# Moving 125 rows between memory and SBUF as 112 rows and 13 rows

## The chip, the cores and the metric

The kernel runs on one core of one Trainium2 chip. The metric is the device time of one execution in microseconds (us); the median of three executions stands for a kernel. A profiled execution is a further one, with the hardware profiler on. Its span is the stretch that the profile covers.

## The reference

1250 nodes carry 1024 float32 features each (`x`), and 20000 directed edges carry a source, a destination and a weight. Four layers follow one another, each with a normalisation of the features in front and its result added to `x`:

```python
x = x + _L0_gnn_ref(_layernorm(x), edge_index, edge_weight, ...)   # encode, weighted sum over edges, decode
x = x + _L0_ffn_ref(_layernorm(x)[None], L0_ffn_rhs)[0]            # product of int8-rounded operands
x = x + _L1_gnn_ref(_layernorm(x), W1, b1, Wg, bg, src, dst)       # 4 rounds of tanh-weighted sums
x = x + _L1_ffn_ref(_layernorm(x)[None], W_r, W_k, W_v, mu_r, mu_k)[0]  # sigmoid gate, relu squared
return x
```

## The kernel before

**Tiles.** The 1250 nodes are cut into ten tiles of 125 rows (`TN = 125`), one row to a partition. The 20000 edges are laid out as 125 rows of 160. The embedding size of 500 is cut into four blocks of 125. What is cut along 1024 (the encoder weights, the integer operand `rhs`, `W1`, the feed-forward weights `W_ffn`) lies on 128 partitions instead.

**Engines.** One program is written for each engine, with semaphores between them. SyncE (SP) issues every load and store, in a written order, each on one DMA queue: a DMA adds 16 to its semaphore when it has landed, and whoever needs the data waits for that count. Where a buffer is used again SP first waits until it is free. An issue that finds the queue full holds SP up.

**Stages in order of time.**

- Up to 46 us: SP loads the edges (`src`, `dst`, `edge_w`, one semaphore `ld_edges`), four tiles of `x`, and the encoder weights. VectorE (DVE) waits for all three edge arrays, turns them into keys, and normalises the four tiles (`early_norm`, lines 483 to 499). GpSimd (POOL) reduces the edge extremes over the partitions (line 404). ScalarE (ACT) writes zeros over the matrices (line 932), takes the roots (line 927) and copies the transposed tiles.
- 46 to 268 us: 160 chunks of 125 edges are counted into matrices by TensorE (PE) and DVE, with the dense products of the encoder between them. Tiles 4 to 9 of `x`, `conv` and `lin` are loaded meanwhile.
- 268 to 356 us: the sum over edges (PE, line 1319). `wdec`, `bdec`, `rhs` and the first five tiles of `x` once more (`x_staged`, 2500 KB) are loaded.
- 356 to 558 us: decoding, integer product and graph input. The other five tiles of `x` and `rhs` are loaded again, then `W1`, `b1` and the rows of `Wg`.
- 558 to 862 us: four rounds of the second graph layer.
- 862 to 1247 us: the feed-forward layer, in two halves of five tiles. PE works through 48 blocks of weights of 512 KB; each is loaded by SP (line 371).
- The stores: `store(half, d0, d1)` writes the columns of blocks `d0` to `d1` of one half. SP comes to the stores only after the last load of weights. There are four: the first half whole (2500 KB), then the second half in blocks 0 to 3 (1250 KB), 4 and 5, and 6 and 7 (625 KB each). Each of these waits until DVE has added the products to `X` (line 866, semaphore `y_out`), and the program ends when all four have landed (line 83 of the profile is SP's wait at the end).

Of the kernel before, what the change touches and what calls it, by code (L numbers as in the profile page):

```python
# [26 lines left out]
TN = 125  # L27
# [36 lines left out]
MIX_AT = {5: (0, 1, 2, 3), 6: (4, 5, 6), 7: (7,)}  # L64
STORES = [(0, 4), (4, 6), (6, 8)]
ARENA = 52360
SPLIT = 35744


# [11 lines left out]
def build(nc, x, src, dst, edge_w, wenc_t, benc, wdec_t, bdec, conv, lin_t, rhs, W1, b1, Wg, bg,  # L81
          W_ffn, mu_r, mu_k, out):
    with ExitStack() as ctx:
# [219 lines left out]
        NM = STEPS * PARTS  # L303
        part_list = [(g, t0, cnt, s) for g, (t0, cnt) in enumerate(GROUPS) for s in range(NT)]

        block = ctx.enter_context(nc.Block())


        @block.sync
        def _(sp):  # L310
            sp.dma_start(e_int[:, 0, :], src).then_inc(ld_edges, 16)
            sp.dma_start(e_int[:, 1, :], dst).then_inc(ld_edges, 16)
            sp.dma_start(e_w, edge_w).then_inc(ld_edges, 16)
            for t in range(EARLY):
                sp.dma_start(xin[t], x_t[:, t, :]).then_inc(ld_x[t], 16)
            sp.dma_start(wenc, wenc_t.rearrange("(k p) m -> p k m", p=128)).then_inc(ld_enc, 16)
            sp.dma_start(benc_c[0:TN, :], benc).then_inc(ld_enc, 16)
            for t in range(EARLY, NT):
                sp.wait_ge(ln_out, t - 3 if t < EARLY + 2 else t - 1)
                sp.dma_start(xin[t % 2], x_t[:, t, :]).then_inc(ld_x[t % 2], 16)  # L320
            sp.dma_start(bg_row[0:TN, :], bg.partition_broadcast(TN)).then_inc(ld_small, 16)
            sp.dma_start(mu[:, 0, :], mu_r).then_inc(ld_small, 16)
            sp.dma_start(mu[:, 1, :], mu_k).then_inc(ld_small, 16)

            sp.wait_ge(ln_out, NT)
            sp.dma_start(convw, conv.rearrange("(k p) m -> p k m", p=TN)).then_inc(ld_conv, 16)
            sp.wait_ge(mm, ENC)
            sp.dma_start(linw, lin_t.rearrange("(k p) m -> p k m", p=TN)).then_inc(ld_lin, 16)
            sp.wait_ge(mm, ENC + CONV)
            for k in range(2):  # L330
                sp.dma_start(raw1[k], rhs_t[:, k, :]).then_inc(ld_raw1[k], 16)
            sp.wait_ge(mm, LATER)
            sp.dma_start(wdec, wdec_t.rearrange("(k p) m -> p k m", p=TN)).then_inc(ld_dec, 16)
            sp.wait_ge(edges_done, 1)
            sp.dma_start(bdec_row, bdec.partition_broadcast(TN)).then_inc(ld_bdec, 16)
            for k in range(2, KD):
                sp.wait_ge(rmax, k - 1)
                sp.dma_start(raw1[k % 2], rhs_t[:, k, :]).then_inc(ld_raw1[k % 2], 16)
            sp.wait_ge(counts_set, NT + 1)
            sp.dma_start(x_staged, x_t[:, 0:STAGED, :]).then_inc(ld_staged, 16)  # L340
            sp.wait_ge(mm, NG)
            for k in range(2):
                sp.dma_start(raw2[k], rhs_t[:, k, :]).then_inc(ld_raw2[k], 16)
            for k in range(KD):
                if k >= 2:
                    sp.wait_ge(rq, k - 1)
                    sp.dma_start(raw2[k % 2], rhs_t[:, k, :]).then_inc(ld_raw2[k % 2], 16)
                if k < NT - STAGED:
                    t = STAGED + k
                    sp.dma_start(X[:, t, :], x_t[:, t, :]).then_inc(ld_X[k], 16)  # L350
            sp.wait_ge(dec_mm, 2 * NT)
            sp.dma_start(w1, W1.rearrange("(k p) m -> p k m", p=128)).then_inc(ld_w1, 16)
            sp.wait_ge(q_turned, NT)
            sp.dma_start(b1_row, b1.partition_broadcast(TN)).then_inc(ld_b1, 16)
            sp.wait_ge(xb_ready, NT)
            sp.dma_start(wg_row[0], Wg[0].partition_broadcast(TN)).then_inc(ld_wg[0], 16)
            sp.wait_ge(int_scaled, 2 * NT)
            sp.dma_start(wg_row[1], Wg[1].partition_broadcast(TN)).then_inc(ld_wg[1], 16)

            sp.wait_ge(g0_out, NT)  # L360
            for b in range(2):
                sp.dma_start(w_raw[b][:], W_ffn[b]).then_inc(ld_block[b], 16)
            for k in range(2, STEPS):
                sp.wait_ge(dots, 2 * NT * (k - 1))
                sp.dma_start(wg_row[k % 2], Wg[k].partition_broadcast(TN)).then_inc(ld_wg[k % 2], 16)

            def load_weights(half, first):
                with sp.Fori(first, BLOCKS - 1, 2) as i:
                    for b in range(2):
                        sp.wait_ge(w_lo_set, half * BLOCKS + i + b - 1)  # L370
                        sp.dma_start(w_raw[b][:], W_ffn[bass.ds(i + b, 1)].rearrange("a p m -> p (a m)")
                                     ).then_inc(ld_block[b], 16)

            def store(half, d0, d1):
                sp.wait_ge(y_out, 2 * (half * KD + d1))
                nodes, columns = slice(half * HT, (half + 1) * HT), slice(d0 * 128, d1 * 128)
                sp.dma_start(out_t[:, nodes, columns], X[:, nodes, columns]).then_inc(stored, 16)

            load_weights(0, 2)
            load_weights(1, 0)  # L380
            store(0, 0, KD)
            for d0, d1 in STORES:
                store(1, d0, d1)
            sp.wait_ge(stored, 16 * (1 + len(STORES)))


        @block.gpsimd
        def _(pool):
# [39 lines left out]
                xt = x_staged[:, t, :] if t < STAGED else X[:, t, :]  # L428
                pool.tensor_tensor(xt, xt, bdec_row, ALU.add).then_inc(xb_ready, 1)

            pool.wait_ge(ld_bdec, 16)
            pool.wait_ge(ld_staged, 16)
            for t in range(STAGED):
                add_bias(t)
            pool.wait_ge(rscale, 2)
            for k in range(KD):
                pool.wait_ge(ld_raw2[k % 2], 16 * (k // 2 + 1))
                pool.tensor_tensor(raw2[k % 2], raw2[k % 2], inv_row, ALU.mult).then_inc(rmul, 1)
                if k < NT - STAGED:
                    pool.wait_ge(ld_X[k], 16)  # L440
                    add_bias(STAGED + k)

            with pool.Fori(0, NT) as t:
# [37 lines left out]
        def _(dve):  # L481
# [26 lines left out]
                ins.then_inc(prep, 1)  # L508
                dve.wait_ge(prep, count[0])

            dve.wait_ge(ld_edges, 48)
            then(dve.tensor_copy(e_f, e_int))
            then(dve.tensor_copy(extremes[:, 0, :], e_f[:, 1, :]))
            then(dve.tensor_scalar(extremes[:, 1, :], e_f[:, 1, :], -1.0, None, ALU.mult))
# [14 lines left out]


            def early_norm(t):
                dve.wait_ge(ld_x[t], 16)
                stats(xin[t], t)
                if t >= 2:
                    dve.wait_ge(turned, 2 * t - 2)
                normalise(y[t % 2], xin[t])
# [79 lines left out]
            for c in range(CH + SLOTS - 1):  # L616
                if c < CH:
                    hots(c, c % SLOTS)
                i = c - SLOTS + 1
                if i >= 0:  # L620
                    if i % STARTS == 0:
                        starts = windows_of(i, min(STARTS, CH - i))
                    if i == 0:
                        dve.wait_ge(matrices_zero, 2 * NT * PADN // ZERO)
                    add_chunk(starts[i % STARTS], i % SLOTS, i, first=(i == 0))
                for t, at_chunk in LN_AT.items():
                    if c == at_chunk:
                        dve.wait_ge(ld_x[t % 2], 16 * (t // 2))
                        variance(xin[t % 2], t)
                    if c == at_chunk + 1:  # L630
                        inverse_deviation(t)
                        dve.wait_ge(turned, 2 * t)
                        normalise(y[0], xin[t % 2])
# [101 lines left out]
            def graph_input(t):  # L735

                if t == 0:
                    dve.wait_ge(ld_wg[0], 16)
                    dve.wait_ge(ld_b1, 16)
                dve.wait_ge(g0_mm, t + 1)  # L740
                dve.tensor_tensor(state[:, t, :], bank(4), b1_row, ALU.add).then_inc(g0_out, 1)
                dve.wait_ge(g0_out, t + 1)
                dve.wait_ge(x2_ready, 2 * min(t + 3, NT))
                dve.wait_ge(dots, 2 * t)
                dot_products(state[:, t, :], 0, t)
# [39 lines left out]
            def next_inputs(k, g):  # L785
                t0, cnt = GROUPS[g]
                if k + 1 < STEPS:
                    dve.wait_ge(ld_wg[(k + 1) % 2], 16 * ((k + 1) // 2 + 1))
                    for t in range(t0, t0 + cnt):
                        next_dots(k, t)  # L790
                    bias_and_diag(k + 1, t0, cnt)
# [415 lines left out]
        def _(pe):  # L1207
# [39 lines left out]
            def dense_product(i):  # L1247
# [14 lines left out]
                else:  # L1262
                    j, k = divmod(i - ENC * KD, MB)
                    n = ENC + j
                    if j == 0 and k == 0:
                        pe.wait_ge(ld_conv, 16)
                        pe.wait_ge(mm_out, ENC)
                    elif k == 0:
                        pe.wait_ge(mm_out, n - 2)
# [2 lines left out]
                                         start=(k == 0), stop=(k == MB - 1))  # L1272
                    else:
                        if j == CONV and k == 0:
                            pe.wait_ge(ld_lin, 16)
                        g, m = divmod(j - CONV, MB)
                        c0, cn = COLS[g]
                        last = pe.matmul(bank(n % 3, cn), linw[:, k, m * TN:(m + 1) * TN], hT[:, k, c0:c0 + cn],
# [53 lines left out]
                                        qtile[t % 2][:, f * 128:(f + 1) * 128], identb[0:TN, 0:TN])  # L1332
                last.then_inc(q_turned, 1)

            pe.wait_ge(ld_dec, 16)
            pe.wait_ge(hout_set, 3 * MB)
            for t in range(NT):
                for h in range(2):
# [213 lines left out]
```

## Time and profile before

| | |
|---|---|
| median of 3 executions | 1264.51 us (1263.94 to 1265.29) |
| profiled execution, own time | 1264.99 us |
| its span | 1263.2 us |
| PE busy | 1152.6 us, 91% of the span |
| DVE, ACT, POOL busy | 61%, 43%, 35% |
| bytes moved by the DMA queue of SP | 60.18 MB |
| DMA rate over the span | 48 GB/s |

The table says that PE is busy nearly all the time and that the DMA engines are idle most of it. A share of the span is an average over stages: what a transfer is worth is read where something waits for it.

### The profile page before, as it was taken

How to read it: one execution, taken by the hardware profiler on the slowest of the kernel's cores; microseconds unless marked ns; L12 is line 12 of the kernel's file. 1: busy time of each engine (PE TensorE's matmuls, PEld its weight loads, DVE VectorE, ACT ScalarE, POOL GpSimd, SP SyncE). 2: the span in 40 equal slices, each digit the busy share in tenths (PEclk: the TensorE clock that was granted, in tenths of full speed). 3: DMA queues.
4: the chain of work that ended last, by engine and by line, in shares of the span. 5: the costliest groups of instructions: out<-in, count | busy, mean ns of one | idle time of the engine just before them, and what ended most of it. 6: DMA issues, size and time to landing. Idle time of an engine off the chain costs nothing. (4 is left out here: it accounts for less than half of the span.)

```text
span 1263.2 us, 17028 instructions
## 1 busy us (share of the span) xinstructions
PE 1152.6 (91%) x5732; PEld 873.3 (69%) x5732; DVE 773.4 (61%) x1457; ACT 544.9 (43%) x1034; POOL 439.7 (35%) x391
## 2 busy tenths in 40 slices
PE   1579999999999899979989999897899999999994
PEld 1345655655544455547867788675899998999994
DVE  4567877853546777777787988956542356532221
ACT  7566666632027611044463444534543325433210
POOL 0113333363065101144555455664133332333330
PEclk9999999999999999989999999898799999999997
DMA  5110000023223200010000000100122221222223
GB/s 147 43 47 33 2 32 8 28 74 109 82 86 112 83 25 0 13 53 1 1 17 1 0 0 0 33 0 1 34 67 84 66 67 53 82 84 67 84 93 120
DMA packets 19692, 60.98 MB, mean 48 GB/s; under 512 B 1764, under 2 KB 5413, under 8 KB 19629
## 3 DMA queue, kind: packets, MB, share of 16 engines
q1 hardware_dynamic: 19629, 60.18, 14.4%
q8 instruction: 34, 0.56, 0.2%
q14 instruction: 29, 0.24, 0.1%
HBM read 55.06 MB, written 5.12 MB: 48 GB/s over the span
## 5 line engine op out<-in xcount | busy, mean ns | idle before, releaser
L1461 PE MATMUL ps<-x_hi,w_hi 128*128 128x314 f32 (+1 forms) x768 | 240.9, 314 | 7.6 <-DVE x_lo L850 7.4
L1461 PE MATMUL ps<-x_hi,w_lo 128*128 128x314 f32 (+1 forms) x768 | 237.7, 309 | 0.0
L1461 PE MATMUL ps<-x_lo,w_hi 128*128 128x314 f32 (+1 forms) x768 | 237.6, 309 | 0.0
L451 POOL TENSOR_TENSOR m_lo<-m_scratch,m_hi 125x500 fp32r<-125x500 f32 (+1 forms) x120 | 154.4, 1295 | 140.1 <-ACT m_hi L1071 138.8
L456 POOL TENSOR_TENSOR w_lo<-w_raw,w_hi 128x1024 fp32r<-128x1024 f32 x48 | 115.4, 2404 | 242.3 <-ACT w_hi L1062 242.3
L1425 PE MATMUL ps<-g_hi,m_hi 125*125 125x512 f32 x400 | 163.1, 408 | 17.2 <-POOL m_lo L451 12.4
L1425 PE MATMUL ps<-g_lo,m_hi 125*125 125x512 f32 x400 | 160.9, 402 | 0.0
L1425 PE MATMUL ps<-g_hi,m_lo 125*125 125x512 f32 x400 | 160.6, 401 | 0.0
L760 DVE TENSOR_TENSOR m_scratch<-m_scratch,arena_low 125x500 f32<-125x500 f32 (+1 forms) x120 | 132.0, 1120 | 39.3 <-ACT m_scratch L1096 39.2
L1461 PEld LDWEIGHTS ps<-x_hi,w_hi 128*128 128x128 f32 x768 | 146.6, 191 | 10.8 <-DVE x_lo L850 5.5
L1461 PEld LDWEIGHTS ps<-x_lo,w_hi 128*128 128x128 f32 x768 | 147.2, 192 | 0.0
L1461 PEld LDWEIGHTS ps<-x_hi,w_lo 128*128 128x128 f32 x768 | 147.0, 191 | 0.0
L1071 ACT ACTIVATE m_hi<-m_scratch 125x500 fp32r<-125x500 f32 (+1 forms) x120 | 66.2, 552 | 160.4 <-PE ps L1425 81.3
L956 ACT ACTIVATE arena_high<-arena_high 125x125 bf16<-125x125 bf16 x320 | 108.9, 393 | 51.3 <-DVE arena_high L557 49.1
L574 DVE TENSOR_TENSOR arena_low<-ps,arena_low 125x440 f32 x160 | 98.6, 616 | 49.3 <-PE ps L1244 41.4
L412 POOL TENSOR_TENSOR arena_high<-arena_high 125x125 bf16<-125x125 bf16 x160 | 63.7, 399 | 185.8 <-DVE arena_high L557 155.2
L1242 PEld LDWEIGHTS ps<-arena_high 125*125 125x125 bf16 x480 | 59.1, 140 | 85.0 <-issue 71.8
L1425 PEld LDWEIGHTS ps<-g_hi,m_hi 125*125 125x125 f32 x400 | 76.0, 190 | 38.7 <-issue 8.1
L1242 PE MATMUL ps<-arena_high 125*125 125x220 bf16 x480 | 73.6, 263 | 20.3 <-POOL arena_high L412 8.6
L1425 PEld LDWEIGHTS ps<-g_hi,m_lo 125*125 125x125 f32 x400 | 76.0, 190 | 19.9
L1425 PEld LDWEIGHTS ps<-g_lo,m_hi 125*125 125x125 f32 x400 | 76.2, 191 | 18.6
L1258 PE MATMUL ps<-arena_low,arena_high 128*125 128x416 f32 (+1 forms) x192 | 85.8, 540 | 0.0
(156 smaller groups left out, 1835.0 us busy)
## 6 DMA issues: line engine op xcount, KB each, us to landing
w_raw<-in_W_ffn SPq DMA_DIRECT2D x48, 512.0 KB, 3.5
arena_high<-in_x SPq DMA_DIRECT2D x10, 500.0 KB
arena_high<-in_rhs SPq DMA_DIRECT2D x8, 512.0 KB, 4.3
arena_low<-in_rhs SPq DMA_DIRECT2D x8, 512.0 KB, 3.5
arena_low<-in_x SPq DMA_DIRECT2D x1, 2500.0 KB
arena_low<-in_x SPq DMA_DIRECT2D x5, 500.0 KB
out_x<-arena_low SPq DMA_DIRECT2D x1, 2500.0 KB
arena_high<-in_W SPq DMA_DIRECT2D x1, 2048.0 KB, 9.0
```

Source lines behind the costliest of these rows:

```text
L412: pool.tensor_tensor(lo_hot[b][:, 2, 0:TN], lo_hot[b][:, 3, 0:TN], w_part[:, 2, bass.ds(c + b, 1)].to_broadcast([TN, TN]), ALU.mult).then_ ...
L451: pool.tensor_tensor(m_lo[0:TN, p % RING, m], m_scratch[0:TN, p % RING, m], m_hi[0:TN, p % RING, m].bitcast(F32), ALU.subtract).then_inc(l ...
L456: pool.tensor_tensor(w_lo[b][:], w_raw[b][:], w_hi[b][:].bitcast(F32), ALU.subtract).then_inc(w_lo_set, 1)
L574: dve.tensor_tensor(window, bank(4 + b, 2 * NT * W).rearrange("p (a w) -> p a w", w=W), window, ALU.add).then_inc(chunk_added, 1)
L760: dve.tensor_tensor(m, m, counts16[:, s, t0 * TN:(t0 + cnt) * TN], ALU.mult).then_inc(m_set, 1)
L956: last = act.activation(lo_hot[b][:, p, 0:TN], lo_hot[b][:, 3, 0:TN], ACT.Copy, scale=w_part[:, p, bass.ds(c, 1)])
L1071: act.activation(m_hi[0:TN, p % RING, m], m_scratch[0:TN, p % RING, m], ACT.Copy).then_inc(hi_set, 1)
L1242: pe.matmul(bank(4 + b, NT * W), lo_hot[b][:, p, 0:TN], win_hot[b], start=(p == 0), stop=(p == 2), skip_group_check=True)
L1258: last = pe.matmul(bank(n % 3, cn), wenc[:, k, m * TN:(m + 1) * TN], xlnT[:, k, c0:c0 + cn], start=(k == 0), stop=(k == KD - 1))
L1425: last = pe.matmul(bank(t % 5), lhs[0:TN, slot, m], rhs_s[0:TN, s, :], start=(s == 0 and i == 0), stop=(s == NT - 1 and i == 2))
L1461: last = pe.matmul(bank(2 * b + g, cn, 128), lhs[b][:, w], rhs_s[operand][:, k, c0:c0 + cn], start=(k == 0 and j == 0), stop=(k == KD - 1 ...
```

## The change

Each load and store of 125 rows becomes two DMAs, of rows 0 to 111 and of rows 112 to 124, one issued right behind the other on SP, by a helper `move_rows`. Both add 16 to the semaphore that the one DMA had, so every wait for such a load asks for twice the count (`LANDED = 32`). 32 DMAs of 125 rows are split; loads of 128 rows (`wenc`, `rhs`, `W1`, `W_ffn`) and the small `benc` and `bg` stay as they are. No other engine's instructions change but for the counts they wait for.

```diff
+ROWS = [(0, 112), (112, TN)]
+LANDED = 16 * len(ROWS)
...
+        def move_rows(sp, to, of, landed):
+            for a, b in ROWS:
+                sp.dma_start(to[a:b], of[a:b]).then_inc(landed, 16)
...
-            sp.dma_start(e_int[:, 0, :], src).then_inc(ld_edges, 16)
-            sp.dma_start(e_int[:, 1, :], dst).then_inc(ld_edges, 16)
-            sp.dma_start(e_w, edge_w).then_inc(ld_edges, 16)
+            move_rows(sp, e_int[:, 0, :], src, ld_edges)
+            move_rows(sp, e_int[:, 1, :], dst, ld_edges)
+            move_rows(sp, e_w, edge_w, ld_edges)
             for t in range(EARLY):
-                sp.dma_start(xin[t], x_t[:, t, :]).then_inc(ld_x[t], 16)
+                move_rows(sp, xin[t], x_t[:, t, :], ld_x[t])
...
-            sp.dma_start(wdec, wdec_t.rearrange("(k p) m -> p k m", p=TN)).then_inc(ld_dec, 16)
+            move_rows(sp, wdec, wdec_t.rearrange("(k p) m -> p k m", p=TN), ld_dec)
...
-            sp.dma_start(x_staged, x_t[:, 0:STAGED, :]).then_inc(ld_staged, 16)
+            move_rows(sp, x_staged, x_t[:, 0:STAGED, :], ld_staged)
...
             def store(half, d0, d1):
                 sp.wait_ge(y_out, 2 * (half * KD + d1))
                 nodes, columns = slice(half * HT, (half + 1) * HT), slice(d0 * 128, d1 * 128)
-                sp.dma_start(out_t[:, nodes, columns], X[:, nodes, columns]).then_inc(stored, 16)
+                move_rows(sp, out_t[:, nodes, columns], X[:, nodes, columns], stored)
...
-            sp.wait_ge(stored, 16 * (1 + len(STORES)))
+            sp.wait_ge(stored, LANDED * (1 + len(STORES)))
...
-            dve.wait_ge(ld_edges, 48)
+            dve.wait_ge(ld_edges, 3 * LANDED)
```

The order on SP at the program's start, before the change (a name like arena_high is the part of SBUF written to, in_src the input read, and the last column is rows by elements):

```order
L311 DMA arena_high<-in_src 125x160
L312 DMA arena_high<-in_dst 125x160
L313 DMA arena_high<-in_edge_w 125x160
L315 DMA arena_high<-in_x 125x1024 x4
L316 DMA arena_high<-in_wenc_t 128x8x500
L317 DMA benc_c<-in_benc 125x4
```

The same place in the changed kernel, where all split DMAs have the helper's line 310:

```order
L310 DMA arena_high<-in_src 112x160
L310 DMA arena_high<-in_src 13x160
L310 DMA arena_high<-in_dst 112x160
L310 DMA arena_high<-in_dst 13x160
L310 DMA arena_high<-in_edge_w 112x160
L310 DMA arena_high<-in_edge_w 13x160
L310 DMA arena_high<-in_x 112x1024
L310 DMA arena_high<-in_x 13x1024
...
L322 DMA arena_high<-in_wenc_t 128x8x500
L323 DMA benc_c<-in_benc 125x4
```

DVE's first work waits for six DMAs there instead of three, and the first tile of `x` is behind six instead of three.

The order on SP at the program's end, before the change: the loop over the weights ends, and the four stores follow.

```order
L371 DMA w_raw_56<-in_W_ffn 128x1024
L368 REGISTER_ALU
L368 COMPARE_AND_BRANCH
L377 DMA out_x<-arena_low 125x5x1024
L377 DMA out_x<-arena_low 125x5x512
L377 DMA out_x<-arena_low 125x5x256 x2
```

The same place in the changed kernel:

```order
L374 REGISTER_ALU
L374 COMPARE_AND_BRANCH
L310 DMA out_x<-arena_low 112x5x1024
L310 DMA out_x<-arena_low 13x5x1024
L310 DMA out_x<-arena_low 112x5x512
L310 DMA out_x<-arena_low 13x5x512
L310 DMA out_x<-arena_low 112x5x256
L310 DMA out_x<-arena_low 13x5x256
...
L85 UNCONDITIONAL_BRANCH
```

Four stores have become eight; their places behind the last load of weights and behind their own waits are the same.

## Rows read from the trace of the kernel before

**Rows 1.** The page: busy time, share of the span and instructions of each engine.

```profile
PE 1152.6 (91%) x5732; PEld 873.3 (69%) x5732; DVE 773.4 (61%) x1457; ACT 544.9 (43%) x1034; POOL 439.7 (35%) x391
```

**Rows 2.** Windows: length, busy time by engine (instructions), clock, DMA share, GB/s.

```profile
0.00:46.00 46.00, 7.94 (x34) 6.45 (x35) 19.47 (x61) 32.43 (x42) 3.77 (x18) 1.00 0.40 117
...
268.00:356.00 88.00, 86.90 (x262) 46.92 (x260) 37.18 (x36) 10.36 (x11) 38.41 (x14) 1.00 0.28 95
...
1072.00:1247.00 175.00, 173.16 (x1197) 172.80 (x1196) 58.35 (x88) 54.78 (x89) 55.09 (x23) 0.99 0.26 86
1247.00:1263.20 16.20, 0.00 (x0) 0.00 (x0) 0.14 (x1) 0.00 (x0) 0.00 (x0) 0.59 0.30 110
```

**Rows 3.** SP's own waits from 1236 us on: total, times, longest.

```profile
SPq L377 <- DVE arena_low L866: 13.0, 2, 9.8
SPq L83 <- DMA out_x<-arena_low: 10.7, 1, 10.7
```

**Rows 4.** Timeline of SP, first issues and stores: start, duration, instruction.

```profile
0.74 0.39 SPq L311 DMA_DIRECT2D arena_high<-in_src  x1
...
1.89 1.81 SPq L315 DMA_DIRECT2D arena_high<-in_x  x4
...
1218.19 0.32 SPq L377 DMA_DIRECT2D out_x<-arena_low  x1
...
1222.88 5.15 SPq L377 DMA_DIRECT2D out_x<-arena_low  x1
...
1237.85 6.14 SPq L377 DMA_DIRECT2D out_x<-arena_low  x1
...
1247.17 4.89 SPq L377 DMA_DIRECT2D out_x<-arena_low  x1
```

**Rows 5.** Timeline, the last work of DVE.

```profile
1246.26 0.88 DVE L866 TENSOR_TENSOR arena_low<-arena_low,ps 125x512 f32<-125x512 f32 x2 [0.97 <-PE ps L1483]
```

**Rows 6.** Windows with loads of 125 rows, of 128 rows, and with stores.

```profile
21.00:36.00 15.00, 4.26 (x20) 3.49 (x19) 5.62 (x14) 9.64 (x12) 0.00 (x0) 1.00 0.32 128
...
221.00:223.00 2.00, 2.00 (x13) 1.25 (x12) 1.70 (x6) 0.81 (x3) 0.40 (x1) 1.00 1.00 410
...
1222.90:1237.80 14.90, 14.90 (x108) 14.90 (x107) 3.69 (x8) 1.06 (x1) 4.44 (x2) 1.00 0.33 132
...
1247.20:1261.00 13.80, 0.00 (x0) 0.00 (x0) 0.00 (x0) 0.00 (x0) 0.00 (x0) 0.60 0.34 123
```

**Rows 7.** DMA issues: count, KB each, median us from issue to landing.

```profile
w_raw<-in_W_ffn SPq DMA_DIRECT2D x48, 512.0 KB, 3.5
```

**Rows 8.** Timeline of the first 46 us: DVE, ACT and POOL.

```profile
4.83 0.33 DVE L512 CAST arena_high<-arena_high 125x320 f32<-125x320 int32 x1 [4.69 <-DMA arena_high<-in_edge_w]
...
10.21 0.69 DVE L483 BATCH_NORM_STATS2 st<-arena_high 125x6 f32<-125x512 f32 x1 [0.63 <-DMA arena_high<-in_x]
...
11.83 0.29 ACT L927 ACTIVATE std<-mv,eps 125x1 f32<-125x1 f32 x1 [0.37 <-DVE mv L486]
...
13.43 1.26 POOL L404 PARTITION_ALL_REDUCE arena_high<-arena_high  x1 [10.63 <-issue]
...
19.20 0.28 ACT L927 ACTIVATE std<-mv,eps 125x1 f32<-125x1 f32 x1
...
45.25 1.45 POOL L412 TENSOR_TENSOR arena_high<-arena_high 125x125 bf16<-125x125 bf16 x4 [30.56 <-issue]
```

**Rows 9.** Waits over the span: the two longest for DMA.

```profile
POOL arena_low L429 <- DMA arena_low<-in_x: 35.6, 5, 28.5
...
ACT arena_high L1002 <- DMA arena_high<-in_rhs: 31.5, 6, 22.1
```

**Rows 10.** PE's waits from 262 to 362 us, in full.

```profile
PE ps L1342 <- DVE arena_low L647: 0.8, 1, 0.8
PE ps L1319 <- ACT arena_low L972: 0.7, 1, 0.7
```

**Rows 11.** DMA queues: packets, MB, share of 16 engines.

```profile
q8 instruction: 34, 0.56, 0.2%
```

More of the change, by code:

```diff
@@ L319, in _ @@
                 sp.wait_ge(ln_out, t - 3 if t < EARLY + 2 else t - 1)
-                sp.dma_start(xin[t % 2], x_t[:, t, :]).then_inc(ld_x[t % 2], 16)
+                move_rows(sp, xin[t % 2], x_t[:, t, :], ld_x[t % 2])
             sp.dma_start(bg_row[0:TN, :], bg.partition_broadcast(TN)).then_inc(ld_small, 16)
@@ L325, in _ @@
             sp.wait_ge(ln_out, NT)
-            sp.dma_start(convw, conv.rearrange("(k p) m -> p k m", p=TN)).then_inc(ld_conv, 16)
+            move_rows(sp, convw, conv.rearrange("(k p) m -> p k m", p=TN), ld_conv)
             sp.wait_ge(mm, ENC)
-            sp.dma_start(linw, lin_t.rearrange("(k p) m -> p k m", p=TN)).then_inc(ld_lin, 16)
+            move_rows(sp, linw, lin_t.rearrange("(k p) m -> p k m", p=TN), ld_lin)
             sp.wait_ge(mm, ENC + CONV)
@@ L332, in _ @@
             sp.wait_ge(mm, LATER)
-            sp.dma_start(wdec, wdec_t.rearrange("(k p) m -> p k m", p=TN)).then_inc(ld_dec, 16)
+            move_rows(sp, wdec, wdec_t.rearrange("(k p) m -> p k m", p=TN), ld_dec)
             sp.wait_ge(edges_done, 1)
-            sp.dma_start(bdec_row, bdec.partition_broadcast(TN)).then_inc(ld_bdec, 16)
+            move_rows(sp, bdec_row, bdec.partition_broadcast(TN), ld_bdec)
             for k in range(2, KD):
@@ L349, in _ @@
                     t = STAGED + k
-                    sp.dma_start(X[:, t, :], x_t[:, t, :]).then_inc(ld_X[k], 16)
+                    move_rows(sp, X[:, t, :], x_t[:, t, :], ld_X[k])
             sp.wait_ge(dec_mm, 2 * NT)
@@ L353, in _ @@
             sp.wait_ge(q_turned, NT)
-            sp.dma_start(b1_row, b1.partition_broadcast(TN)).then_inc(ld_b1, 16)
+            move_rows(sp, b1_row, b1.partition_broadcast(TN), ld_b1)
             sp.wait_ge(xb_ready, NT)
-            sp.dma_start(wg_row[0], Wg[0].partition_broadcast(TN)).then_inc(ld_wg[0], 16)
+            move_rows(sp, wg_row[0], Wg[0].partition_broadcast(TN), ld_wg[0])
             sp.wait_ge(int_scaled, 2 * NT)
-            sp.dma_start(wg_row[1], Wg[1].partition_broadcast(TN)).then_inc(ld_wg[1], 16)
+            move_rows(sp, wg_row[1], Wg[1].partition_broadcast(TN), ld_wg[1])
             sp.wait_ge(g0_out, NT)
@@ L364, in _ @@
                 sp.wait_ge(dots, 2 * NT * (k - 1))
-                sp.dma_start(wg_row[k % 2], Wg[k].partition_broadcast(TN)).then_inc(ld_wg[k % 2], 16)
+                move_rows(sp, wg_row[k % 2], Wg[k].partition_broadcast(TN), ld_wg[k % 2])
             def load_weights(half, first):
@@ L429, in add_bias @@
                 pool.tensor_tensor(xt, xt, bdec_row, ALU.add).then_inc(xb_ready, 1)
-            pool.wait_ge(ld_bdec, 16)
-            pool.wait_ge(ld_staged, 16)
+            pool.wait_ge(ld_bdec, LANDED)
+            pool.wait_ge(ld_staged, LANDED)
             for t in range(STAGED):
@@ L439, in _ @@
                 if k < NT - STAGED:
-                    pool.wait_ge(ld_X[k], 16)
+                    pool.wait_ge(ld_X[k], LANDED)
                     add_bias(STAGED + k)
@@ L531, in early_norm @@
             def early_norm(t):
-                dve.wait_ge(ld_x[t], 16)
+                dve.wait_ge(ld_x[t], LANDED)
                 stats(xin[t], t)
@@ L627, in _ @@
                     if c == at_chunk:
-                        dve.wait_ge(ld_x[t % 2], 16 * (t // 2))
+                        dve.wait_ge(ld_x[t % 2], LANDED * (t // 2))
                         variance(xin[t % 2], t)
@@ L737, in graph_input @@
                 if t == 0:
-                    dve.wait_ge(ld_wg[0], 16)
-                    dve.wait_ge(ld_b1, 16)
+                    dve.wait_ge(ld_wg[0], LANDED)
+                    dve.wait_ge(ld_b1, LANDED)
                 dve.wait_ge(g0_mm, t + 1)
@@ L787, in next_inputs @@
                 if k + 1 < STEPS:
-                    dve.wait_ge(ld_wg[(k + 1) % 2], 16 * ((k + 1) // 2 + 1))
+                    dve.wait_ge(ld_wg[(k + 1) % 2], LANDED * ((k + 1) // 2 + 1))
                     for t in range(t0, t0 + cnt):
@@ L1265, in dense_product @@
                     if j == 0 and k == 0:
-                        pe.wait_ge(ld_conv, 16)
+                        pe.wait_ge(ld_conv, LANDED)
                         pe.wait_ge(mm_out, ENC)
@@ L1274, in dense_product @@
                         if j == CONV and k == 0:
-                            pe.wait_ge(ld_lin, 16)
+                            pe.wait_ge(ld_lin, LANDED)
                         g, m = divmod(j - CONV, MB)
@@ L1333, in turn_q @@
                 last.then_inc(q_turned, 1)
-            pe.wait_ge(ld_dec, 16)
+            pe.wait_ge(ld_dec, LANDED)
             pe.wait_ge(hout_set, 3 * MB)
```

## The prediction

> **What bounds the kernel now.** I read the page first. PE is busy 91% of the span [rows 1], so nothing that only moves bytes should matter, unless some stage waits for bytes. The windows by stage say which do not. From 268 to 356 us PE is busy 86.90 of 88 us, from 1072 to 1247 us 173.16 of 175; but in the last 16.2 us no engine computes, while the DMA engines are 0.30 busy [rows 2]. In the first 46 us PE works 7.94 us, and ACT, with 32.43, is the busiest [rows 2]. So two stages are left for a change of loads and stores: the end and the start.
>
> The end is read from the timeline of SP and the waits. DVE's last add starts at 1246.26 and takes 0.88 us, to 1247.14 [rows 5]. SP issues the fourth store at 1247.17, but the issue takes 4.89 us, as the two stores before it took 5.15 and 6.14 [rows 4], where an unhindered issue takes 0.39 [rows 4]: the queue is full. At 1252.06 SP starts its last wait, 10.7 us for the stores to land [rows 3], to 1262.8; the span ends 0.4 us later, at 1263.2. So 16.0 us lie between the last add and the end.
>
> Why so long? The fourth store is 640,000 bytes, 5.2 us at the 123 GB/s that run from 1247.2 to 1261 us [rows 6]. But 13.8 us at that rate are 1.70 MB: 1.06 MB of earlier stores were still queued when the last began. SP reaches the stores only after its last load, the rate is 132 GB/s while PE still works [rows 6], and 5.12 MB need 40 us of it.
>
> What sets the rate is the DMA share. Stores of 125 rows keep 0.33 and 0.34 of the 16 engines busy, loads of 125 rows 0.32 at 128 GB/s, a load of 128 rows 1.00 at 410 GB/s [rows 6]. 0.32 is 5 engines of 16, and 5 is the largest number up to 16 that divides 125; 16 divides 128. I infer that rows are dealt in equal shares. If so, 112 rows (16 times 7) go to 16 engines, and 13 rows to 13. No row shows 112 or 13 rows. The Trainium skill, page "DMA: Bandwidth & Descriptors", section "Why a DMA increments its semaphore by 16 and not by 1", has that rule for the number of engines; the shares of 125 and 128 rows agree with it.
>
> **The change part by part.**
>
> *The end.* Nearest rows for the new rate: 410 GB/s for 128 rows (loads, 4 KB pieces), or the stores' own 123 GB/s on 5 engines times 16/5, 394. Both bounds count: no better than 410, no worse than the present 123. I take 390, since in the old rows stores go as fast as loads on the same five engines [rows 6]. Two conditions follow. First, the backlog: 4.48 MB of stores precede the last, and from the first store's issue at 1218.19 to the last one's at 1247.17 [rows 4] there are 29 us, so any rate above 155 GB/s has them landed in time. At 390 each earlier store is done long before the next is allowed to start (1237.85 and 1247.17 are waits for DVE, 9.8 us the longest [rows 3]). Second, the last store alone: a weight load of 524,288 bytes on 128 rows lands 3.5 us after its issue [rows 7]; 1.3 us of that are bytes at 390 to 410 GB/s, so 2.2 us do not depend on size. The last store has 640,000 bytes: 1.65 us. Its second part is issued 0.4 us after the first (an issue takes 0.39 [rows 4]). So it lands at 1247.17 + 2.2 + 1.65 + 0.4 = 1251.4, and with the 0.4 us after the wait the span ends at 1251.8 instead of 1263.2: 11.4 us gained. If the second issue hides under the first part's bytes, 11.8. At half the rate the store takes 3.3 us: 9.8 us gained. At the old rate nothing.
>
> *The start.* DVE's first work waits 4.69 us for three edge arrays [rows 8]. An issue takes about 0.38 us (0.74 to 1.89 us for three) [rows 4]; six end at about 3.0 instead of 1.89. The transfer of 240,000 bytes took up to 1.9 us at 128 GB/s and shrinks to 0.6. With the fixed 2.2 us from above the last pair lands at 5.2 at the latest, 0.5 us later than now; if the present landing was set by the bytes, at 4.4, 0.3 earlier. I take 0. Then the first tile of `x`: DVE waits 0.63 us for it [rows 8]; its two parts are issued by 3.8 us and are there by 7.4 (3.8 plus 3.5), so this wait goes. Behind it ACT waited only 0.37 us for DVE before its first root at 11.83; the later roots, as at 19.20, follow without a wait, since ACT writes zeros until then [rows 8]. So at most 0.37 us is passed on. POOL's reduction at 13.43 and its first product at 45.25 come after 10.63 and 30.56 us of idling for nothing that the profile shows [rows 8]; they may not move with either. I count 0.2 us gained, between 0.4 gained and 0.5 lost.
>
> *The middle.* 32 DMAs become 64, so SP spends 32 times 0.38 to 0.45 us (1.81 us for four [rows 4]), about 13 us, on issues that lie in its long waits. Loads of 125 rows land about three times sooner. The two longest DMA waits show what this frees: POOL 28.5 us for five tiles of `x` (2.56 MB, 20 us at 128 GB/s, 6.3 at 410), ACT 22.1 us for `rhs`, which queues behind `wdec` [rows 9]. Both lie between 268 and 356 us, where PE computes without a break: its only waits are 0.8 and 0.7 us, for DVE and ACT [rows 10]. What is late next is PE itself, so I count 0. If that cover were gone, up to 28.5 us would count; but PE would have to be done 28 us sooner. From 356 us on POOL's adds start earlier and meet other work of DVE: 0.5 us either way.
>
> The Trainium skill speaks against splitting: the page "DMA: Bandwidth & Descriptors", section "Rules for kernel authors", advises against two transfers to disjoint halves of the partitions, as both use the same 16 engines anyway. By that rule the sum would be 0 with some issue time lost. The shares above (0.33 against 1.00) show that here the one transfer does not use 16, so the rule's reason is missing.
>
> *Sum.* 11.4 + 0.2 + 0 = 11.6 us off the profiled execution's 1264.99: 1253.4. That execution lies 0.5 us above the median of 1264.51, so I predict **1252.8** us.
>
> **The rivals.**
>
> *Spread, but slower per engine (10%).* Sixteen engines may share something that five don't: ports into SBUF, or the memory's write side. For it: no row has a store on 16 engines. Against it: loads reach 410. At half the rate the time is 1254.4; at 155 GB/s, just before the backlog returns, the last store takes 4.1 us: 1255.3. The Trainium skill, page "SBUF — State Buffer", section "Door 1: The DMA port swizzle", has groups of four partitions that share ports with those 32 further; by it runs of seven rows would sometimes meet on one port, and the time would lie between the forecast and 1254.4. No row here shows it.
>
> *Something small lost in the middle (3%).* A granted clock that falls in another place, or POOL and DVE meeting more often: 1.5 to 4 us, so 1254.5 to 1257. The three executions before differ by 1.35 us.
>
> *More gained (5%).* If the first chunks begin earlier or a wait after 356 us shortens: 1250 to 1251.5.
>
> *The change does not do it (5%).* If 112 rows still go to five engines or fewer, as 125 do, the end stays, and each piece adds an issue: 1264.5 to 1265.5. For it: no row with 112. Against it: 128 rows do spread.
>
> *Slower (2%).* Instruction code comes through the same DMA engines: 34 packets [rows 11], one in 37 us. A burst on five engines leaves eleven free for it; bursts on all sixteen do not. The large loads and stores (`x_staged` 2.56 MB, `wdec`, `conv`, `lin` together 4.0 MB, stores 5.12 MB) are 29 us of bursts at 410 GB/s, the longest 6.3. A fetch caught in one could hold PE for what is left of the burst. It decides when more than 11.6 us are lost, two of the longest bursts in full; three (18.9) would give 1252.8 + 18.9 = 1271.7. Against it: between 1072 and 1247 us the weight loads fill all engines again and again, and PE still works 173.16 of 175 us [rows 2].
>
> **How the numbers follow.** My forecast, 1251.5 to 1254.2, has 75%; with the slower store (10%), the larger gain (5%) and a part of the small loss the range of 1250.6 to 1256.2 holds a good 8 in 10; beyond it lie the cases without spreading and the slower one. A measurement of this kernel can tell about 0.2%, 2.5 us, from no change. Faster by more: 75 + 10 + 5 + 3 = 93%. Within: 4%, most of the case without spreading. Slower: 3%, the rest of it and the burst.
>
> **What the profile would show.** Right: the DMA share near 1.0 in the loads and stores that were 0.32 to 0.34; SP's store issues at 0.3 to 0.5 us; gaps without DMA between the stores; the last wait of SP about 3.5 us instead of 10.7, with the last add still near 1247; POOL's 28.5 us wait shorter, with PE's stage from 268 to 356 us as long as before. Wrong: a share of 0.33 in the stores; a last add that moves by more than 1 us either way; a last store that lands more than 6 us after its issue.

## The result and the profile after

| | before | after |
|---|---|---|
| median | 1264.22 us (1263.6 to 1265.29, 4 executions) | 1256.18 us (1253.42 to 1256.71, 4 executions) |
| profiled execution | 1264.99 us, span 1263.2 | 1253.42 us, span 1251.6 |

The ratio is 0.9935, with a 95% interval of 0.9923 to 0.9948. The forecast was 1252.8 us, with a range of 1250.6 to 1256.2. The profiled execution came out at the forecast's own sum, 1253.4; but it is the fastest of its four, and the median lies 3.4 us above the forecast, 0.02 us inside the range. Both facts need an explanation.

In the changed kernel a line behind the helper has a number that is 6 higher than before. All split DMAs have the helper's line 310, and SP waits at the end in line 85.

The windows of the changed kernel, by stage (columns as in [rows 2]):

```profile
0.00:46.00 46.00, 8.22 (x35) 6.73 (x36) 19.28 (x61) 32.31 (x42) 4.04 (x18) 1.00 0.41 117
...
268.00:356.00 88.00, 87.22 (x263) 47.13 (x262) 43.58 (x35) 8.53 (x9) 41.28 (x15) 1.00 0.37 100
356.00:436.00 80.00, 73.34 (x228) 32.84 (x227) 53.85 (x94) 48.09 (x51) 31.30 (x13) 0.98 0.25 76
...
1072.00:1247.00 175.00, 173.31 (x1197) 172.96 (x1197) 58.32 (x87) 54.75 (x89) 55.06 (x23) 0.99 0.31 92
1247.00:1251.60 4.60, 0.00 (x0) 0.00 (x0) 0.30 (x2) 0.00 (x0) 0.00 (x0) 0.84 0.48 139
```

Against [rows 2], the stretch without computing at the end is 4.6 us instead of 16.2. PE's stages from 268 and from 1072 us are as full as before. The decoding, from 356 us, is new in this table: the kernel before has this row there.

```profile
356.00:436.00 80.00, 75.41 (x238) 33.90 (x239) 52.37 (x96) 48.00 (x52) 33.88 (x15) 1.00 0.26 87
```

In the changed kernel PE is busy 2.1 us less in these 80 us, and its clock has fallen once (0.98 instead of 1.00).

**The end.** First SP's own waits from 1236 us on, then its timeline at the stores:

```profile
SPq L310 <- DVE arena_low L872: 21.0, 2, 12.5
SPq L85 <- DMA out_x<-arena_low: 3.1, 1, 3.1
```

```profile
1218.34 0.99 SPq L310 DMA_DIRECT2D out_x<-arena_low  x2
...
1223.04 2.43 SPq L310 DMA_DIRECT2D out_x<-arena_low  x2
...
1238.01 0.84 SPq L310 DMA_DIRECT2D out_x<-arena_low  x2
...
1247.33 0.84 SPq L310 DMA_DIRECT2D out_x<-arena_low  x2
```

DVE's last add now starts at 1246.42 and ends at 1247.30 (it ended at 1247.14 before, [rows 5]). Two issues take 0.84 us where one took 4.89 [rows 4], and the wait for landing is 3.1 us instead of 10.7 [rows 3]. The windows within the stores say why:

```profile
1223.00:1224.00 1.00, 1.00 (x9) 1.00 (x8) 0.02 (x1) 0.00 (x0) 1.00 (x1) 1.00 1.05 426
1228.00:1229.00 1.00, 1.00 (x10) 1.00 (x9) 0.00 (x0) 0.00 (x0) 0.00 (x0) 1.00 1.01 199
...
1242.00:1243.00 1.00, 1.00 (x9) 1.00 (x8) 0.00 (x0) 0.00 (x0) 0.00 (x0) 1.00 0.00 0
...
1249.00:1250.00 1.00, 0.00 (x0) 0.00 (x0) 0.00 (x0) 0.00 (x0) 0.00 (x0) 1.00 1.00 287
```

The DMA share reaches 1.0 in each store, where it was 0.33 (in the second it falls off early, to a mean of 0.54 from 1230 to 1235 us). The engines are idle at 1242 us: nothing is queued ahead of the last store.

**The start.** DVE's first work and the first root of ACT:

```profile
4.70 0.33 DVE L518 CAST arena_high<-arena_high 125x320 f32<-125x320 int32 x1 [4.56 <-DMA arena_high<-in_edge_w]
...
11.37 0.28 ACT L933 ACTIVATE std<-mv,eps 125x1 f32<-125x1 f32 x1
```

Against [rows 8], DVE waits 4.56 us instead of 4.69 in spite of three more issues, and the first root comes 0.46 us earlier. POOL's first product, at 45.25 before, starts at 44.98. Whether that is more than scatter is asked further down, over all profiles.

**The decoding.** The late tiles of `x` are waited for less; these are POOL's and ACT's waits over the span:

```profile
POOL arena_low L444 <- DMA arena_low<-in_rhs: 48.3, 7, 15.0
ACT arena_high L1008 <- DMA arena_high<-in_rhs: 24.4, 6, 11.6
POOL arena_low L435 <- DMA arena_low<-in_x: 22.7, 2, 21.3
```

and POOL's wait for `rhs` in the kernel before:

```profile
POOL arena_low L438 <- DMA arena_low<-in_rhs: 24.5, 7, 6.7
```

ACT's longest wait for `rhs` has halved against [rows 9]. POOL's longest wait for `x`, the one for the first five tiles together, is 21.3 us instead of 28.5; for the late tiles that leaves 1.4 us (22.7 less 21.3) instead of 7.1 (35.6 less 28.5). POOL waits longer for the `rhs` that comes behind them, 48.3 us in all instead of 24.5. What POOL's earlier adds did is in the timeline of the changed kernel from 360 us on, of all engines:

```profile
360.06 2.35 POOL L435 TENSOR_TENSOR arena_low<-arena_low,arena_high 125x1024 f32<-125x1024 f32 x1 [1.36 <-DMA arena_low<-in_x]
...
362.37 2.35 POOL L444 TENSOR_TENSOR arena_low<-arena_low,arena_high 128x1024 f32<-128x1024 f32 x1
...
363.25 2.03 DVE L505 TENSOR_SCALAR arena_high<-arena_low,mv,rstd 125x1024 f32<-125x1024 f32 x1
...
364.68 2.81 POOL L435 TENSOR_TENSOR arena_low<-arena_low,arena_high 125x1024 f32<-125x1024 f32 x1
...
369.42 0.99 PE L1337 MATMUL ps<-identb,arena_high 125*128 125x125 bf16 x8 [2.17 <-ACT arena_high L1021]
...
370.21 8.43 PE L1348 MATMUL ps<-arena_high,arena_low 125*125 125x512 f32 x16
```

and the same place in the kernel before:

```profile
364.72 2.35 POOL L429 TENSOR_TENSOR arena_low<-arena_low,arena_high 125x1024 f32<-125x1024 f32 x1 [3.08 <-DMA arena_low<-in_x]
...
366.33 1.28 DVE L499 TENSOR_SCALAR arena_high<-arena_low,mv,rstd 125x1024 f32<-125x1024 f32 x1
...
371.77 0.61 PE L1331 MATMUL ps<-identb,arena_high 125*128 125x125 bf16 x8 [1.42 <-ACT arena_high L1015]
372.22 7.08 PE L1342 MATMUL ps<-arena_high,arena_low 125*125 125x512 f32 x16
```

Read it as one chain. Before, POOL waits 3.08 us for a late tile (L429) and starts its add at 364.72; DVE's normalisation of the first decoded tile (L499) meets the add's end and takes 1.28 us. After, the tile is there sooner, so POOL goes from the add (L435) straight to the next product with `rhs` (L444), at 362.37, and the normalisation, at 363.25, meets the beginning of it: 2.03 us. In both kernels it ends 0.54 to 0.56 us after POOL's instruction (367.61 after 367.07, 365.28 after 364.72). ACT rounds that tile, PE turns it, so PE waits 2.17 us instead of 1.42. Then comes a second loss: the eight turns take 0.99 us instead of 0.61, and the sixteen matmuls behind them 8.43 instead of 7.08. The windows of 8.2 us after that wait show the clock, of the changed kernel and of the one before:

```profile
369.60:377.80 8.20, 8.20 (x23) 3.98 (x22) 3.28 (x7) 5.65 (x6) 1.51 (x1) 0.80 0.42 126
```

```profile
372.30:380.50 8.20, 8.20 (x29) 3.75 (x28) 4.64 (x10) 5.66 (x6) 1.71 (x1) 1.00 0.29 100
```

A mean of 0.80 over 8.2 us is 3.3 us at the lower level (1.2 GHz instead of 2.4); the kernel before stays at 1.00.

How long the stage became is read best between two instructions of PE that all kernels have: the first matmul of the sum over edges (L1319, L1325) and the first matmul with `ones` of the second graph layer (L1394, L1400). Before:

```profile
269.20 3.04 PE L1319 MATMUL ps<-arena_low 125*125 125x418 f32 x8 [0.70 <-ACT arena_low L972]
...
554.95 1.04 PE L1394 MATMUL ps<-arena_high,ones 125*125 125x125 f32 x8
```

After:

```profile
266.11 6.20 PE L1325 MATMUL ps<-arena_low 125*125 125x418 f32 x17 [0.70 <-ACT arena_low L978]
...
554.97 1.04 PE L1400 MATMUL ps<-arena_high,ones 125*125 125x125 f32 x8
```

The distance is 285.75 us before and 288.86 after: 3.1 us are lost between them. This profiled execution happened to reach the sum over edges 3.1 us earlier, so nothing is to be seen of the loss at 555 us, nor in its time. What is lost behind 555 us is told in the account of the prediction.

### The profile page after: what moved, and what is told of

The parts are those of the page before. It is cut to its first block and busy times, and to the rows that moved or that the text cites. A ratio compares the mean times of both kernels' runs of the same rounds, so it can differ in the third digit from the quotient of the medians.

```text
span 1251.6 us, 17060 instructions
## 1 busy us (share of the span) xinstructions
PE 1148.8 (92%) x5732; PEld 870.4 (70%) x5732; DVE 781.4 (62%) x1457; ACT 544.9 (44%) x1034; POOL 441.9 (35%) x391
## 3 DMA queue, kind: packets, MB, share of 16 engines
q1 hardware_dynamic: 20397, 60.18, 16.1%
## 5 line engine op out<-in xcount | busy, mean ns | idle before, releaser
L1325 PE MATMUL ps<-arena_low 125*125 125x416 f32 (+1 forms) x240 | 84.5, 513 | 0.7 <-ACT arena_low L978 0.7
```

The lines of the kernel that those rows point to most:

```text
L1325: last = pe.matmul(bank(a % 4, cn), h2[:, s, m * TN:(m + 1) * TN], edges[:, s, c0:c0 + cn], start=(s == 0), stop=(s == NT - 1))
```

## The experiments

Theory A: the end is worth about 11 us and the start next to nothing, the late tiles of `x` cost about 3 us, and this by POOL's adds meeting DVE. Its rivals: the loss comes from the other loads or from DMA bursts as such; there is no loss, only scatter between executions; the late adds are not the link between the tiles and PE. The first four kernels ran beside 17 executions of the kernel before (median 1264.45, 1261.27 to 1270.04), the last four beside 17 others (1264.09, 1261.29 to 1266.09). "Distance" is the one just explained, in the profiled execution of each.

**Stores alone.** The kernel before with only the stores split:

```diff
-                sp.dma_start(out_t[:, nodes, columns], X[:, nodes, columns]).then_inc(stored, 16)
+                move_rows(sp, out_t[:, nodes, columns], X[:, nodes, columns], stored)
-            sp.wait_ge(stored, 16 * (1 + len(STORES)))
+            sp.wait_ge(stored, LANDED * (1 + len(STORES)))
```

> Only the four stores are split into 112 and 13 rows; all loads stay as before. Theory A (the end gains its 11.4 us, and the split loads cost 3 to 4 us in the decoding stage, where GpSimd's bias adds, started sooner, hold up VectorE's normalisation): about 1252.8 us, some 3.4 us faster than the whole change (1256.2). Theory B (the executions after differ only by where TensorE's granted clock falls; the loads cost nothing): within 1 us of the whole change, about 1256. Theory C (the loads gain too): slower than the whole change, 1257 or more. All three expect a DMA share near 1.0 in the stores and a last wait of about 3 us.

Measured: 1252.61 us (1249.79 to 1254.51, 6 executions), ratio 0.9898 (0.9879 to 0.9918), distance 285.91. By the median the stores alone give more than the whole change. The profile's end is the same as the changed kernel's (last wait 3.1 us).

**Loads alone.** The changed kernel with the stores whole again:

```diff
-                move_rows(sp, out_t[:, nodes, columns], X[:, nodes, columns], stored)
+                sp.dma_start(out_t[:, nodes, columns], X[:, nodes, columns]).then_inc(stored, 16)
-            sp.wait_ge(stored, LANDED * (1 + len(STORES)))
+            sp.wait_ge(stored, 16 * (1 + len(STORES)))
```

> All loads of 125 rows are split, the stores stay as before. Theory A: slower than the kernel before by 2 to 4 us (1266 to 1268). Theory B: within 1 us of it (1264.2), perhaps 0.3 faster from the start. Theory C: 1 us or more faster (below 1263).

Measured: 1266.61 us (1263.59 to 1270.23, 12), ratio 1.0015 (0.9999 to 1.0031), distance 288.69. The split loads bring nothing and probably cost 2 us; the interval touches 1.

**All but the late tiles.** The changed kernel, with the five loads of `x` while decoding in one piece:

```diff
-                    move_rows(sp, X[:, t, :], x_t[:, t, :], ld_X[k])
+                    sp.dma_start(X[:, t, :], x_t[:, t, :]).then_inc(ld_X[k], 16)
-                    pool.wait_ge(ld_X[k], LANDED)
+                    pool.wait_ge(ld_X[k], 16)
```

> The whole change, but the five loads of x that are made while decoding stay whole (125 rows). Theory A: GpSimd's bias adds come as late as before there, VectorE's normalisations of the decoding stage take 0.8 to 1.3 us again instead of up to 2.8, and the time is about 1253, 3 us faster than the whole change. Theory B: within 1 us of the whole change, about 1256.

Measured: 1252.7 us (1250.24 to 1253.76, 6), ratio 0.9894 (0.9876 to 0.9913), distance 285.63. With 27 of the 32 DMAs split the loss is gone, so it does not come from the other loads. PE's first turn and the matmuls behind it, in this kernel:

```profile
371.05 0.61 PE L1337 MATMUL ps<-identb,arena_high 125*128 125x125 bf16 x8 [1.24 <-ACT arena_high L1021]
371.50 7.08 PE L1348 MATMUL ps<-arena_high,arena_low 125*125 125x512 f32 x16
```

**The change again**, without an edit, beside the three above:

> The changed kernel unaltered, for its scatter: 1256.2 as a median, single executions between 1253.4 and 1256.8. Theory A and B both expect that the executions with a lower mean granted clock (0.976 instead of 0.979) are 2 to 3 us longer.

Measured: 1256.34 us (1251.16 to 1258.25, 6), ratio 0.9916 (0.9894 to 0.9938), distance 288.84. The median is 3.6 to 3.7 us above the stores alone and above all but the late tiles. The ranges overlap, and so do the intervals at their edges; it is the distance that separates them. The six executions run from 1251.16 us, at a mean granted clock of 0.980, to 1258.25, at 0.974, so single executions differ by more than the loss. In the profile of this run the sum over edges begins at 269.48, as before, and the loss stays to be seen: the last add starts at 1251.26, 5.0 us later than in [rows 5]. Of these, 3.4 us are there at the first matmul with `ones` (558.32), the rest comes behind it. PE's rows are those of the changed kernel:

```profile
372.73 0.92 PE L1337 MATMUL ps<-identb,arena_high 125*128 125x125 bf16 x8 [2.11 <-ACT arena_high L1021]
373.45 8.50 PE L1348 MATMUL ps<-arena_high,arena_low 125*125 125x512 f32 x16
```

**Late adds held back.** The changed kernel with one more wait: each late add of POOL starts only after DVE's normalisation of the decoded tile.

```diff
                     pool.wait_ge(ld_X[k], LANDED)
+                    pool.wait_ge(ln_out, NT + k + 1)
                     add_bias(STAGED + k)
```

> The whole change, and in front of each of GpSimd's bias adds of the five late tiles of x a wait until VectorE has normalised tile k, so that the add begins behind that normalisation and not in the middle of it or ahead of it. Theory A (the early adds meeting the normalisation are what costs): VectorE's normalisation of the first decoded tile is down from 1.9 to 2.0 us to 1.3 or less, the decoding stage is 73 to 74 us long again (first to last add of the decoded tiles) instead of 76.4, and the time is 1252 to 1253.5. Rival (it is the loads as such, by their traffic on 16 engines, that slow the stage): no gain on the whole change, 1255.5 to 1257.

Measured: 1252.06 us (1250.07 to 1254.07, 5), ratio 0.9909 (0.9893 to 0.9926), distance 285.80. The first late tiles are issued as early as in the change (353.26 us, there 353.41), and the loss is gone all the same; so it is the time at which POOL does its adds, and the products with `rhs` behind them, not the transfers. In its timeline (lines one higher still behind the edit) the add waits 5.74 us for the normalisation, which takes 0.81 us:

```profile
363.10 0.81 DVE L506 TENSOR_SCALAR arena_high<-arena_low,mv,rstd 125x1024 f32<-125x1024 f32 x1
364.06 2.36 POOL L435 TENSOR_TENSOR arena_low<-arena_low,arena_high 125x1024 f32<-125x1024 f32 x1 [5.74 <-DVE arena_high L506]
...
368.07 0.61 PE L1338 MATMUL ps<-identb,arena_high 125*128 125x125 bf16 x8 [0.96 <-ACT arena_high L1022]
368.52 7.08 PE L1349 MATMUL ps<-arena_high,arena_low 125*125 125x512 f32 x16
```

Its median is the lowest, 4.1 us below the change. The times do not show that gain by themselves: each against the kernel before that ran beside it, the ratios are 0.9909 here and 0.9935 and 0.9916 for the change, and the intervals overlap. It is again the distance that shows it. Against the stores alone there is no difference.

**Late tiles alone.** The kernel before with only those five loads split:

```diff
-                    sp.dma_start(X[:, t, :], x_t[:, t, :]).then_inc(ld_X[k], 16)
+                    move_rows(sp, X[:, t, :], x_t[:, t, :], ld_X[k])
-                    pool.wait_ge(ld_X[k], 16)
+                    pool.wait_ge(ld_X[k], LANDED)
```

> The kernel before with nothing split but the five loads of x made while decoding. Theory A: the whole loss of the split loads is here, so slower than before by 2 to 4 us, 1266 to 1268, and the first tile's normalisation takes about 2 us. Rival (the loss needs several of the split loads together, the edges or the first five tiles among them): within 1 us of before, 1263.5 to 1265.5.

Measured: 1266.98 us (1261.34 to 1271.62, 12), ratio 1.0021 (1.0008 to 1.0035), distance 288.73. Five split loads alone make the kernel slower. By the medians it is 2.9 us, by the ratio 1.0 to 4.4.

**Stores of 62 and 63 rows, and of 100 and 25.** The first experiment with other rows, to try what sets the number of engines:

```diff
-ROWS = [(0, 112), (112, TN)]
+ROWS = [(0, 62), (62, TN)]     # the one
+ROWS = [(0, 100), (100, TN)]   # the other
```

> Only the stores are split, but into 62 and 63 rows. Theory A (a transfer runs on as many engines as the largest number up to 16 that divides its rows: 62 on 2, 63 on 9): two engines carry 38 of 125 rows each instead of 25, so the stores that took 42 us from 1219 us on take 64, and the kernel is slower than before, about 1286. Rival (two transfers in flight instead of one are what helps): faster than before, 1253 to 1258.

Measured: 1291.66 us (1291.27 to 1292.06, 2), ratio 1.0219 (1.0197 to 1.0241). The windows, in the first store's 62 rows and after the last add:

```profile
1219.00:1235.00 16.00, 16.00 (x116) 16.00 (x115) 4.50 (x10) 1.48 (x2) 4.78 (x2) 1.00 0.13 37
1250.00:1262.00 12.00, 0.00 (x0) 0.00 (x0) 0.00 (x0) 0.00 (x0) 0.00 (x0) 0.50 0.13 47
```

> Only the stores are split, into 100 and 25 rows. Theory A (10 engines and 5): the busiest engines carry 15 rows instead of 25, the last store needs 3.1 us for its bytes instead of 5.2, the share while both parts run is 0.6, and the time is 1254 to 1255. Rival (two in flight): the same as 112 and 13 rows, 1252.6.

Measured: 1255.1 us (1255.0 to 1255.19, 2), ratio 0.9930 (0.9909 to 0.9951), with this window in a part of 100 rows:

```profile
1226.00:1228.00 2.00, 2.00 (x16) 2.00 (x15) 0.00 (x0) 0.00 (x0) 0.00 (x0) 1.00 0.65 227
```

A share of 0.13 is 2 engines of 16, and 2 is the largest number up to 16 that divides 62; 0.65 is about 10, the largest that divides 100. Two DMAs in place of one are thus not what helps: two halves made the kernel 27.6 us slower than before. That is 5.7 us more than the expected 1286: the two engines moved 37 to 47 GB/s, where two fifths of the 123 to 132 GB/s that five engines move [rows 6] would be 49 to 53.

## Why the prediction was right, and where its sum was off

**The number of engines follows from the number of rows: right.** The kernel before showed this for 125 and 128 rows. With 62, 100 and 112 rows there are now shares of 0.13, 0.65 and 1.0. That each engine gets equally many rows was inferred, and no run tries it.

**The end, 11.4 us: right in size and in mechanism.** The span ends at 1251.6, forecast 1251.8. From the end of the last add to the end of the span it is 4.3 us instead of 16.1, so 11.8 us are gained there. From the last store's issue to the end of the last wait it is 0.84 + 3.1 = 3.9 us, forecast 4.2. The expected rate of 390 GB/s was wrong for this store: it ran at 287. That is 0.6 us more for its bytes, so the part that does not depend on size must be smaller than the 2.2 us taken from the weight loads. The rival of a slower store was true as to the rate, and for the second store more than for the last. It cost next to nothing, since no backlog returned: the 4.48 MB ahead of the last store were through by 1242 us, under 24 us after the first issue, which is more than 185 GB/s on average, pauses included, where 155 were needed. The stores alone give 1252.61, 11.8 us below the kernel before by the medians.

**The start, 0.2 us: not shown either way.** In the five profiles with split early loads DVE's first work starts at 4.55 to 4.70 us, in the five without at 4.76 to 4.85; but POOL's first product starts at 44.60 to 45.68 with them and at 44.96 to 45.27 without, so nothing of it is to be seen by 45 us. The wait of 0.63 us for the first tile of `x`, from which the term was worked out, stands in one profile only: the four others with whole early loads start that work at 9.53 to 9.63 us without it. Nor can the times tell; all but the late tiles (1252.7) and the stores alone (1252.61) differ by less than their scatter.

**Nothing in the stage from 268 to 356 us: right.** PE is busy 87.22 us there, before 86.90.

**The middle, "POOL's adds start earlier and meet other work of DVE: 0.5 us either way": mis-sized.** This is the term that failed. The mechanism was named, but its price is 3.1 us of distance, 3.4 of the median. The 0.5 us came from no row; they stood for the meeting itself, not for what hangs on it, and PE hangs on it. In the changed kernel the parts are: 0.75 us more wait before the first turn, 0.4 and 1.35 us for the turn and the sixteen matmuls at the lower clock, and a second wait of 2.10 us at 404.08 where the others are about 0.7, another 1.4. That makes 3.9 us. DVE's first to last decoding add accordingly lie 77.6 us apart (357.1 to 434.7), before 73.5 (360.2 to 433.7), and 1.0 of these 4.1 us is given back by 555 us, at the last turn and behind it: before, the clock falls there (0.72 from 440.5 to 446.5 us, the turn takes 1.02 us), in the changed kernel it does not (1.00, and 0.61 us). The second wait has the same cause, here with the add itself: the normalisation at 397.12 meets POOL's add at 397.02 and takes 2.81 us.

```profile
397.12 2.81 DVE L505 TENSOR_SCALAR arena_high<-arena_low,mv,rstd 125x1024 f32<-125x1024 f32 x1
...
404.08 0.61 PE L1337 MATMUL ps<-identb,arena_high 125*128 125x125 bf16 x8 [2.10 <-ACT arena_high L1021]
```

When the change ran again there was no second wait; the first three parts were 0.69, 0.31 and 1.42 us, 2.4 of 3.1, and another 0.5 is a longer wait before the last turn (3.56 us instead of 3.09). So the lower clock behind the first long wait costs 1.7 us in both profiles.

The distance does not hold the whole loss. From the sum over edges to the last add it is 977.06 us before and 976.14 to 977.10 in the five other kernels with whole late tiles or held adds, but 980.31 in the changed kernel and 981.76 to 981.78 in the other three profiles with split late tiles and free adds: 3.3 to 4.7 us. About 1.5 us of this are lost in all four near 645 us, in the second graph layer. Before, the clock falls while PE is on its way to a wait for DVE, and the wait shrinks by what PE loses:

```profile
644.75 0.49 PE L1425 MATMUL ps<-g_hi,m_hi 125*125 125x512 f32 x1 [1.29 <-DVE state L777]
...
638.90:642.40 3.50, 3.50 (x10) 2.66 (x10) 3.39 (x5) 2.86 (x6) 2.07 (x3) 0.51 0.00 0
```

In the changed kernel it falls behind that wait, where PE works without a break (10 matmuls in this window, 16 in the kernel before):

```profile
644.83 0.50 PE L1431 MATMUL ps<-g_hi,m_hi 125*125 125x512 f32 x1 [2.85 <-DVE state L783]
...
646.00:649.50 3.50, 3.50 (x10) 2.67 (x9) 3.32 (x12) 0.01 (x1) 0.18 (x1) 0.52 0.00 0
```

The wait is 2.79 to 2.86 us in these four profiles and 1.3 in the six others. That the early adds move this fall of the clock was not tried by itself. The changed kernel's profile gets 1.5 us back behind 715 us, where its clock does not fall (1.00 from 715 to 727 us, before 0.86); the other three do not get it back.

That the profiled execution came out at 1253.4 is thus luck: it had reached the sum over edges 3.1 us early and got 1.5 us back behind 715 us. That the median stayed inside the range, by 0.02 us, is luck too: the forecast of 1251.5 to 1254.2, with 75%, missed it. Of the signs of being wrong that the prediction named, a last add that moves by more than 1 us is seen when the change ran again (5.0 us).

The rival that said "something small lost in the middle", at 1254.5 to 1257, is the case that came true, with both of its mechanisms, and it had been given only 3%. The forecast's lower part is what the kernel does when the late tiles stay whole (1252.7) or their adds are held back (1252.06). The sum has small slips: 1253.4 less 0.5 is 1252.9, not 1252.8, and 3.8 plus 3.5 is 7.3; no reading rests on them.

All ten profiles stand in two groups. Where the late tiles are split and the adds free (the change twice, loads alone, late tiles alone) the distance is 288.69 to 288.86 us. Elsewhere, the kernel with held adds included, it is 285.63 to 285.95.

The Trainium skill, page "SBUF — State Buffer", section "SBUF: two separate sides", says that some work of DVE and POOL shares a pair of ports, which one instruction keeps for its whole length while the other stands still. The rows agree nearly: the normalisation takes 0.81 us alone, and 0.54 to 0.56 us of it lie behind the end of POOL's instruction when it starts beside one, where by that rule all of it would.

**The rule against splitting.** By the rule of the Trainium skill that the prediction weighed (page "DMA: Bandwidth & Descriptors", section "Rules for kernel authors") the sum would have been 0. The stores alone (ratio 0.9898) decide against it for 125 rows cut into 112 and 13. Cut into 62 and 63 the stores were slower than whole (1.0219), as the advice would have it, but for another reason: fewer engines (a share of 0.13 instead of 0.33).

**What stays open.** Why the clock falls after the first long wait is not settled. In the four profiles with a first wait of 2.00 to 2.17 us it fell, in the others, with 0.96 to 1.42, it did not; but the wait of 2.10 us at 404.08 in the changed kernel was followed by turns of 0.61 us, at the full level. So the length of the wait alone does not decide. Nor is it known why some executions reach the sum over edges at 265.3 to 266.1 us and others at 268.7 to 269.9; kernels with the same loads, as the stores alone (269.14) and the stores of 62 and 63 rows (266.14), show both. The traces do show where they part: from 46 to 100 us the granted clock is 0.97 in the four early profiles and 0.91 to 0.94 in the six late ones, so it falls there for longer. The split loads are not what decides it.

## What to carry to other kernels

Look at the DMA share of a large transfer before its size: a share of 0.33 at 125 rows said that eleven engines stood idle, and a cut into 112 and 13 rows, not into halves, put them to work. Split only what something waits for: the stores at the end gave the whole gain, and the loads gave at most some tenths and took 3 us or more back. A load that lands sooner lets its consumer run sooner, so ask what that consumer then meets; one wait that holds it in its old place beside the others can be worth more than the early data.

## What was not expected of the hardware

- At a share of 1.0 to 1.05 the stores run at different rates: 426 GB/s in the first (4096 bytes to a row and node), 199 in the second (2048), 287 in the last (1024). So a full share does not mean a full rate. No run here shows why, nor whether the length of the pieces has to do with it.
- Two issues take 0.8 to 1.0 us, but those of the second store took 2.43 us, with only the first store ahead of it.
- POOL's instruction that starts while the normalisation still runs is longer too, 2.81 us instead of 2.35: 0.46 us more, nearly what the normalisation still needs then (0.54 to 0.56).
